# A Fourier-operator vision tower on one core: forward DFT along y in one 512-column pass per unit, both turns in a row, sixteen-tile convolution

## The edit

The convolution of layers 1 to 4 is written as sixteen 32x32 matmuls of 512 columns, one for each image quarter and tile, in place of eight 64x64 ones whose weights were block-diagonal over two images. The order of image quarters in PSUM changes with it, and the load of mixed modes follows. The forward DFT along y becomes one pass of 512 columns for the whole unit, its sixteen tiles walked along diagonals. Both turns write to buffers of their own and stand in a row on VectorE, with the copies of mixed modes between them. On TensorE the second convolution stands ahead of the last spread, and the DFT behind the first variance and the first inverse DFT along x. The first step of the statistics stands ahead of the last turn.

```diff
-    ht = sb("hturn", [P, 32, 2, C])
-    xsq = sb("xsq", [P, 2, 4 * CH])
-    xt = xsq[:, 0].rearrange("p (q b c k) -> p q b c k", b=2, c=8, k=32)
-    sq = xsq[:, 1].rearrange("p (a n) -> p a n", a=4)
+    turn = sb("turn", [P, 3, 4 * CH])
+    ht = turn[:, 0:2].rearrange("p i (x y c) -> p i y c x", x=32, y=2)
+    xt = turn[:, 1].rearrange("p (q b c k) -> p q b c k", b=2, c=8, k=32)
+    sq = turn[:, 2].rearrange("p (a n) -> p a n", a=4)
...
-    g1 = xsq.rearrange("p s (x n) -> p s x n", x=2)
-    g2 = ht[:].rearrange("p a b c -> p (a b c)").rearrange("p (s x n) -> p s x n", s=2, x=2)
+    g1 = turn[:, 1:3].rearrange("p s (x n) -> p s x n", x=2)
+    g2 = turn[:, 0].rearrange("p (s x n) -> p s x n", s=2, x=2)
...
-                    n = 8 * i + 2 * g + ip
+                    n = 8 * ip + 2 * g + i
...
         def pointwise(u, w):
...
-            for ip in range(2):
-                for r in range(2):
-                    for p in range(2):
-                        rows = slice(64 * r, 64 * r + (64 if k else 6))
-                        wt = (conv[rows, k - 1] if k else f0[rows]).rearrange("p a b -> p (a b)")
-                        m = mm(ps[64 * p:64 * p + 64, 2 * ip + r, :], wt, h[b][rows, g, 2 * ip + p, w, :],
-                               start=True, stop=(k == 0))
+            for n in range(16 if k else 0):
+                a, c = n % 4, (n + n // 4) % 4
+                rows = slice(32 * a, 32 * a + 32)
+                part = 32 * (c // 2 + c % 2 * 2)
+                mm(ps[part:part + 32, a // 2 + a % 2 * 2, :], conv[rows, k - 1, :], h[b][rows, g, c, w, :],
+                   start=True, stop=False)
+            for n in range(0 if k else 8):
+                ip, r, p = n // 4, n // 2 % 2, n % 2
+                rows = slice(64 * r, 64 * r + 6)
+                m = mm(ps[64 * p:64 * p + 64, 2 * ip + r, :], f0[rows].rearrange("p a b -> p (a b)"),
+                       h[b][rows, g, 2 * ip + p, w, :], start=True, stop=True)
...
-        def forward_y(u, ip):
+        def forward_y(u):
             f = forwards(u)
-            need(pe, ht_done, 2 * f + ip + 1)
+            need(pe, ht_done, 2 * f + 2)
             m = mixing(u + 1)
-            if m is not None and ip == 0:
+            if m is not None:
...
             for yh in range(2):
-                for quad in range(4):
-                    for cq in range(4):
-                        m = mm(ps[32 * cq:32 * cq + 32, 4 + quad, 256 * ip:256 * ip + 256],
-                               dft_y[32 * quad:32 * quad + 32, yh, :],
-                               ht[32 * quad:32 * quad + 32, :, yh, 8 * cq:8 * cq + 8].rearrange("p x c -> p c x"),
-                               start=(yh == 0), stop=(yh == 1))
+                for n in range(16):
+                    quad, cq = n % 4, (n + n // 4) % 4
+                    rows = slice(32 * quad, 32 * quad + 32)
+                    m = mm(ps[32 * cq:32 * cq + 32, 4 + quad, :], dft_y[rows, yh, :],
+                           ht[rows, :, yh, 8 * cq:8 * cq + 8, :], start=(yh == 0), stop=(yh == 1))
...
             if last:
-                for j in range(4):
+                for j in range(3):
                     spread(u - 1, j)
+            if now:
+                pointwise(u, 1)
+            if last:
+                spread(u - 1, 3)
             if m is not None:
                 mix(u, m, 0, 0)
                 mix(u, m, 0, 1)
-            if now:
-                pointwise(u, 1)
-                if stage(u)[0]:
-                    inverse_y(u, 1)
+            if now and stage(u)[0]:
+                inverse_y(u, 1)
             if m is not None:
                 mix(u, m, 1, 0)
                 mix(u, m, 1, 1)
-            if turning:
-                forward_y(u - 1, 0)
             if now:
                 variance(u, 0)
             if following:
                 inverse_x(u + 1, 0)
             if turning:
-                forward_y(u - 1, 1)
+                forward_y(u - 1)
...
         def turn_h(u, ip):
...
             need(dve, h_done, 2 * u + ip + 1)
-            need(dve, fy_mm, 2 * f + ip)
-            need(dve, m3_mm, 4 * heads(u))
-            v.transpose(ht[:].rearrange("p a b c -> p (a b c)"),
+            need(dve, fy_mm, f)
+            if ip == 0:
+                need(dve, m3_mm, 4 * heads(u))
+            else:
+                need(dve, fx_mm, f)
+                need(dve, m2_mm, 2 * NSTEP * heads(u))
+            v.transpose(turn[:, ip],
                         h[b][:, g, 2 * ip:2 * ip + 2].rearrange("p a w n -> p (a w n)")).then_inc(ht_done, 1)
...
-            if m is not None:
-                for t in range(2):
+            for t in range(2):
+                if turning:
+                    turn_h(u - 1, t)
+                if m is not None:
                     if fresh(m):
                         for i in range(4):
                             centred(m, 4 * t + i)
                     mix_copy(m, t)
-            if turning:
-                turn_h(u - 1, 0)
-                turn_h(u - 1, 1)
             if following:
                 turn_z(u + 1, 0)
...
+            if now:
+                first_statistic(u)
             if following:
                 turn_z(u + 1, 1)
```

More of the change, by code:

```diff
@@ L96, in constants @@
     row = np.arange(P)
-    own = (row[:, None] // C % 2 == np.arange(2)[None, :])
     own0 = (row[:, None] % 64 // 3 == np.arange(2)[None, :])
@@ L117, in constants @@
     out = dict(k_ident=np.eye(P), k_blk=np.kron(np.eye(IG), np.ones((C, 1))),
-               k_dft_y=dft_y, k_dft_x=dft_x, k_idft_x=idft_x, k_idft_y=idft_y, k_own=own, k_own0=own0,
+               k_dft_y=dft_y, k_dft_x=dft_x, k_idft_x=idft_x, k_idft_y=idft_y, k_own0=own0,
                k_centre=centre, k_ones_w=ones_w.reshape(P, 64), k_sel=sel.reshape(P, 2 * P), k_minus=minus,
@@ L229, in tokenizer @@
     warm = sb("warm", [P, 1])
-    g1 = xsq.rearrange("p s (x n) -> p s x n", x=2)
-    g2 = ht[:].rearrange("p a b c -> p (a b c)").rearrange("p (s x n) -> p s x n", s=2, x=2)
+    g1 = turn[:, 1:3].rearrange("p s (x n) -> p s x n", x=2)
+    g2 = turn[:, 0].rearrange("p (s x n) -> p s x n", s=2, x=2)
     dft_y, dft_x = sb("dft_y", [P, 2, 32]), sb("dft_x", [P, 2, 2, 2, KROWS])
     idft_x, idft_y = sb("idft_x", [P, 2, 2, S]), sb("idft_y", [P, S])
-    conv, f0 = sb("conv", [P, LAYERS, 2, C]), sb("f0", [P, 2, C])
+    conv, f0 = sb("conv", [P, LAYERS, C]), sb("f0", [P, 2, C])
     ones_w, minus = sb("ones_w", [P, 2, 32]), sb("minus", [P, 2])
@@ L246, in tokenizer @@
     f0_raw, conv_raw, cb_raw = raw[:, 512:544], raw[:, 544:672], raw[:, 672:677]
-    f3_raw, own, own0 = raw[:, 677:678], raw[:, 678:680], raw[:, 680:682]
+    f3_raw, own0 = raw[:, 677:678], raw[:, 680:682]
     f0_sum, conv_sum = raw[:, 682:683], raw[:, 683:687]
@@ L269, in tokenizer @@
     NST = 5
-    NSETUP = 24
+    NSETUP = 23
     NSTEP = 8
@@ L360, in _ @@
         views = [(sel_f, "k_sel"), (mask3, "k_mask3"), (centre, "k_centre"), (f0_raw, "l_fc0"), (conv_raw, "l_conv"),
-                 (cb_raw, "l_cb"), (f3_raw, "l_fc3"), (own, "k_own"), (own0, "k_own0")]
+                 (cb_raw, "l_cb"), (f3_raw, "l_fc3"), (own0, "k_own0")]
         assert len(consts) + len(views) == NSETUP
@@ L665, in _ @@
         s.then_inc(setup_v, 1)
[L666 to L669, removed]
+        v.tensor_copy(conv[:].rearrange("p l c -> p (l c)"), conv_raw).then_inc(setup_v, 1)
         need(dve, setup_mm, 1)
@@ L715, in turn_x @@
             f = forwards(u)
[L716 to L719, removed]
+            need(dve, fy_mm, f + 1)
+            v.transpose(turn[:, 1], ps[:, 4:8, :].rearrange("p a n -> p (a n)")
                         ).then_inc(xt_done, 1)
@@ L729, in turn_z, with first_statistic @@
                         ps[:, 2:4, :].rearrange("p i (n c) -> p i c n", c=16)).then_inc(zt_done, 1)
-        def statistics(u):
+        def first_statistic(u):
             need(dve, rs_done, u + 1)
@@ L734, in statistics @@
                                    ).then_inc(st_done, 1)
+        def statistics(u):
             need(dve, st_done, NST * u + 1)
@@ L852, in head @@
                     if j == 0:
-                        need(act, fy_mm, 2 * forwards(u))
+                        need(act, fy_mm, forwards(u))
                     need(act, m3_mm, 4 * hi + j // 2)
```

## The program it belongs to

```python
# x: (128, 64, 64, 3); sixteen-image batches in the original, independent per image
h = layer_norm(x @ fc0_w + fc0_b, ln0_g, ln0_b)              # 32 channels
for i in range(4):
    # keep 2 x 12 x-modes and 12 y-modes, mix channels per mode, transform back
    x1 = spectral_conv(h, w1r[i] + 1j * w1i[i], w2r[i] + 1j * w2i[i])
    x2 = einsum('bchw,oc->bohw', h, conv_w[i]) + conv_b[i]   # 1x1 convolution
    h = layer_norm(x1 + x2, ln_g[i], ln_b[i])
    if i < 3:
        h = gelu(h)
h = gelu(h @ fc1_w + fc1_b)                                  # 32 -> 128
h = gelu(h @ fc2_w + fc2_b)                                  # 128 -> 64
tokens = h @ fc3_w + fc3_b                                   # one value per pixel
# then one attention layer and one routed FFN over the tokens (not touched here)
```

## The kernel as it stood

| | |
|---|---|
| time, median of 3 runs | 5908.65 us (5886.66 to 5909.31) |
| profiled execution | 5913.13 us, span 5911.3 us |
| TensorE busy | 4685.9 us (79%), mean granted clock 0.834 |
| VectorE busy | 2992.9 us (51%) |
| ScalarE busy | 3195.3 us (54%) |
| GpSimd busy | 576.2 us (10%) |
| DMA | 365.62 MB, mean 62 GB/s |

### One profiled run, no edit

The page is one execution under the profiler, slowest core; times in us unless marked ns, Lnnn a source line. Parts: engine busy times, 40 slices in busy tenths (PEclk is TensorE's granted clock), DMA queues, the critical chain, the costliest instruction groups (busy, mean ns, idle before and its releaser), DMA issues. The chain is left out here.

```text
span 5911.3 us, 188419 instructions
## 1 busy us (share of the span) xinstructions
PE 4685.9 (79%) x88170; PEld 2115.1 (36%) x88170; DVE 2992.9 (51%) x2907; ACT 3195.3 (54%) x2497; POOL 576.2 (10%) x164
## 2 busy tenths in 40 slices
PE   6778777887888888777888887877888887866766
PEld 2334333222344443222344442222444432214555
DVE  6676765212766663114666662116666652126455
ACT  4445455666555556666555556675555566653222
POOL 1111110000111110001111110001111110000000
PEclk8788888898789989897888999887888998876555
DMA  2332332100333232000332331002223321002010
GB/s 44 125 113 80 108 89 76 53 7 6 82 93 94 77 114 62 11 5 18 103 88 77 112 85 50 9 4 60 82 77 109 84 71 38 4 12 84 22 32 14
DMA packets 372460, 365.62 MB, mean 62 GB/s; under 512 B 249086, under 2 KB 307838, under 8 KB 370302
## 3 DMA queue, kind: packets, MB, share of 16 engines
q1 hardware_dynamic: 371710, 353.94, 20.9%
HBM read 246.89 MB, written 106.95 MB: 60 GB/s over the span
## 5 line engine op out<-in xcount | busy, mean ns | idle before, releaser
L804 ACT ACTIVATE h<-ps,cb 128x2048 f32<-128x2048 f32 x320 | 631.3, 1973 | 859.7 <-PE ps L454 782.0
L792 POOL TENSOR_TENSOR xsq<-h 128x2048 f32<-128x2048 f32 x160 | 576.0, 3600 | 4618.6 <-ACT h L804 4618.6
L679 DVE TENSOR_TENSOR h<-ps,h 128x1024 f32<-128x1024 f32 x640 | 739.0, 1217 | 328.8 <-PE ps L471 328.8
L711 DVE STREAM_TRANSPOSE hturn<-h 128x2048 f32<-128x2048 f32 x256 | 590.5, 2307 | 459.0 <-issue 337.4
L816 ACT ACTIVATE h<-h,bet,gam 128x2048 f32<-128x2048 f32 x320 | 670.3, 2095 | 161.5 <-DVE h L679 161.5
L512 PE MATMUL ps<-hturn,dft_y 32*32 32x256 f32 x16384 | 617.5, 601 | 132.3 <-DVE hturn L711 115.0
L442 PE MATMUL ps<-h,conv 64*64 64x512 f32 x4096 | 655.2, 765 | 39.0 <-DVE tok L782 25.9
L454 PEld LDWEIGHTS ps<-idft_y,zturn 28*64 28x64 f32 x32768 | 518.5, 193 | 296.5 <-issue 296.3
L847 ACT ACTIVATE xsq<-ps,b 128x1024 f32<-128x1024 f32 x512 | 542.2, 1110 | 89.8 <-PE ps L573 81.4
L584 PE MATMUL ps<-xsq,f 128*64 128x512 f32 x2048 | 532.1, 643 | 60.3 <-ACT hturn L855 55.9
L454 PE MATMUL ps<-idft_y,zturn 28*64 28x64 f32 x32768 | 555.8, 283 | 17.7 <-issue 17.7
(11 more groups left out here) (151 smaller groups left out, 4213.7 us busy)
## 6 DMA issues: line engine op xcount, KB each, us to landing
mix_w<-scr_w SPq DMA_DIRECT2D x336, 384.0 KB, 4.7
scr_x<-xs SPq DMA_DIRECT2D x128, 288.0 KB, 3.7
xm<-scr_x SPq DMA_DIRECT2D x512, 72.0 KB, 2.2
scr_y<-ym SPq DMA_DIRECT2D x96, 384.0 KB, 6.4
yx<-scr_y SPq DMA_DIRECT2D x512, 72.0 KB
mix_w<-in_l_mix SPq DMA_DIRECT2D x48, 384.0 KB, 4.9
scr_w<-mix_w SPq DMA_DIRECT2D x48, 384.0 KB, 2.7
scr_p<-pos_s SPq DMA_DIRECT2D x8, 1024.0 KB, 3.9
```

The source lines that it names most:

```text
L679: v.tensor_tensor(hv, ps[:, 4 + 2 * (j % 2):6 + 2 * (j % 2), :], hv, ALU.mult).then_inc(z_done, 1)
L711: v.transpose(ht[:].rearrange("p a b c -> p (a b c)"), h[b][:, g, 2 * ip:2 * ip + 2].rearrange("p a w n -> p (a w n)")).then_inc(ht_done, 1)
L792: nc.gpsimd.tensor_tensor(sq, hv, hv, ALU.mult).then_inc(sq_half, 1)
L804: s.activation(h[b][:, g, :, w, :], ps[:, 0:4, :], ACT.Identity, bias=cb[:, k:k + 1]).then_inc(y_cp, 1)
```

## Measured

New time over old: 1.0134, so slower.

| | before | after |
|---|---|---|
| time, median | 5908.98 us (5886.66 to 5916.32, 4 runs) | 5987.95 us (5977.26 to 5990.85, 4 runs) |
| profiled span | 5911.3 us | 5988.7 us |
| TensorE busy | 4685.9 us | 4499.5 us |
| mean granted clock | 0.834 | 0.780 |

The ratio is 1.0134 (95% interval 1.0114 to 1.0153): 79 us slower, with 186 us less busy time on TensorE. The other engines' busy time moved by under 16 us.

A forecast was written before the change was run, and what follows sets the result against it. A chain through three engines, with none busy throughout, was taken to set each unit's period; 0.85 us less in each of 128 units, 109 us, gave 5800 us, 8 times in 10 between 5610 and 5930.

The forecast's parts named there:

- The convolution falls from 1.95 to about 1.1 us: Convolution half on TensorE: sixteen tiles run as freely as the variance matmuls' four, so 1.95 us becomes about 1.1.
- The chain runs through scaling, normalisation and second copy, as in one unit of the kernel before: Units feeding a transform: a chain through three engines, no engine busy throughout, sets the period, 23.26 us in one unit.
- One DFT pass takes about 4.0 us, two took 4.6: Forward DFT along y on TensorE: one pass about 4.0 us instead of two halves at 2.31 us each.
- Scaling ends 8.15 us and the copy 12.3 us into the unit: VectorE scaling ends at 8.15 us instead of 8.99; normalisation and copy out of PSUM at 12.3 instead of 13.1.
- Variance and inverse DFT take 1.9 us together, and idle stretches may cost clock, which a small gain in head units cancels: TensorE after the second copy: 1.9 us, then the DFT ends at 18.2; clock loss and head-unit gain assumed to cancel.
- The term that was set to zero: Clock lost through TensorE's idle stretches, taken as cancelled by a little gain in head units.
- 0.85 us in each of 128 units: Every unit that feeds a transform ends 0.85 us sooner, 109 us over the run.
- The way to the other side: Convolution stays near 2.0 us, late spread delays scaling 0.85 us, 0.9 us more per unit: 6025 us; slower given 0.15.

## Afterwards

### Why the prediction was wrong

The forecast was 5800 us, 0.85 us less in each of 128 units; measured were 5987.95 us, 79 us more than before. The main cause is the new order on TensorE, in two places. The last spread, put behind the second convolution, delays the fourth scaling: putting only that back took the changed kernel to 5899.84 us, 88 us less. And the wait that the first DFT half used to fill now leaves TensorE at half its clock for the work behind it: filling the wait with matmuls of constants, and nothing else, took the changed kernel to 5883.26 us, 105 us less. Both together, with half as much filler, so that it did not stand in the way, gave 5801.10 us, 187 us less. That this lies at the forecast does not bear out its sum, as two of the points below show: the unit it was read from was not a typical one, and units that mix gained what it did not count.

- *The convolution falls from 1.95 to about 1.1 us.* It did at the full clock, 1.15 us; 41 of the 76 second convolutions in units of layers 1 to 4 that do not mix modes ran below it, at a median of 2.01. Alone on the kernel before, it took 66 us off (5840.43 against 5906.22 us).
- *The chain runs through scaling, normalisation and second copy, as in one unit of the kernel before.* This failed for most units. In the unit that it was read from, the second convolution ran at the full clock; of the same 76 units of the kernel before, only 6 were so. In the other 70 it ran below it and took 3.54 us (median), and the second copy waited for TensorE, 1.68 us (median), not for the normalisation. So the short convolution had more to give than the 0.85 us of the forecast: alone it took 1.5 us off a unit of these layers (24.2 to 22.7), and the rest of the change lost that and more (24.8). The unit just before the one that was read, in the timeline of the kernel before (L442 is the convolution, L816 the normalisation, L454 the inverse DFT along y, L804 the copy):

```profile
2018.16 3.69 PE L442 MATMUL ps<-h,conv 64*64 64x512 f32 x16
2019.87 2.09 ACT L816 ACTIVATE h<-h,bet,gam 128x2048 f32<-128x2048 f32 x1 [0.17 <-DVE h L679]
2021.78 2.21 PE L454 MATMUL ps<-idft_y,zturn 28*64 28x64 f32 x128
2024.02 1.98 ACT L804 ACTIVATE h<-ps,cb 128x2048 f32<-128x2048 f32 x1 [2.07 <-PE ps L454]
```

- *One DFT pass takes about 4.0 us, two took 4.6.* The pass took 4.04 us. The 4.6 counted the second half twice; the first half of that unit took 3.12 us, and over the run two halves had a mean of 4.82 us (617.5 us for 128 pairs):

```profile
2046.37 3.12 PE L512 MATMUL ps<-hturn,dft_y 32*32 32x256 f32 x64
```

- *Scaling ends 8.15 us and the copy 12.3 us into the unit.* In one unit of layers 1 to 4 of the changed kernel, from 2049.73 us, they ended 8.2 and 12.2 us into it.
- *Variance and inverse DFT take 1.9 us together, and idle stretches may cost clock, which a small gain in head units cancels.* This step failed. TensorE idled for 3.13 us, and the two then took 3.36 us at a granted clock of 0.50, half the full one, in that unit, with the first variance at a median of 1.94 us over the 76 units of layers 1 to 4 without mixing (1.06 before), and head units gained nothing (+2 us in 30). The DFT ended 19.6 us into the unit instead of the forecast 18.2, later than before (about 19.1). The term that was set to zero was worth some 105 us, by what filling the wait gave back.
- *0.85 us in each of 128 units.* This failed too. In 28 of the 128 the convolution is that of layer 0, which keeps its eight matmuls, so the term had nothing to take off there, and the second one takes 3.69 us at the low clock. Standing ahead of the last spread, it held VectorE's fourth scaling back by 2.60 us; the period rose from 20.5 to 23.7 us, 59 us over 21 units, three quarters of the net loss.
- *The way to the other side was sixteen tiles that slow each other, a convolution of 2.0 us and a spread held back by it, for 6025 us.* The wait was the right one, the reason was not: sixteen tiles took 1.15 us at the full clock, and it was layer 0's old convolution and the low clock that made it long.
- *Not foreseen:* units that mix modes gained 3 us each at the median (35.2 to 32.2), 34 us in all. With the DFT in two passes again, the first ahead of the variance, that gain was gone (35.1 us), though the whole was faster (5831.73 us). So it comes with the single pass or its place; the two were not tried apart.

Less work on a busy engine need not be less time: TensorE had 186 us less to do and the kernel took 79 us longer, since part of what was moved had filled a wait.

### What to carry to other kernels

Before a sum is read from one unit, look whether that unit is typical: here it was one of 6 in 76. Before work is moved away from a wait, ask what the engine does there instead, and price what follows on TensorE at half the clock from rows at that clock in the same trace. Check a reordering against every kind of unit that the loop runs through: a piece of work that became short in most of them can still be long in the one that it did not touch. Filler matmuls show whether the clock is the cause, but they must end before the wait does at the low clock as well.

### What the runs showed of the hardware

The forward DFT along y hardly feels TensorE's clock. In the kernel before, a half of 256 columns took 2.31 us (median of 206 at a granted clock over 0.95) and 2.38 us (median of 41 at 0.55 or less); the single pass of 512 columns took 4.02 us (median of 32) and 4.08 us (median of 6) at the same two levels. 32 of the 256 halves took over 2.5 us, the 3.12 us above among them, and why is not shown. The variance matmuls, which read contiguous rows, go from 1.06 to 1.94 us, and the sixteen-tile convolution from 1.15 to 2.01. A layer-0 unit of the kernel before, in the timeline and by stretch (length, busy us and instructions of TensorE, its weight loads, VectorE, ScalarE and GpSimd, then the granted clock, the DMA share and GB/s):

```profile
1486.31 2.38 PE L512 MATMUL ps<-hturn,dft_y 32*32 32x256 f32 x64 [0.26 <-DVE hturn L711]
...
1488.62 1.94 PE L555 MATMUL ps<-xsq,ones_w 128*32 128x512 f32 x8
```

```profile
1486.30:1488.60 2.30, 2.29 (x64) 1.00 (x64) 0.00 (x0) 1.81 (x1) 0.00 (x0) 0.50 0.25 52
1488.60:1490.50 1.90, 1.90 (x14) 0.20 (x8) 1.71 (x1) 0.00 (x0) 0.00 (x0) 0.50 0.03 9
```

So something other than the array's clock sets most of its time; sixteen tiles at once do not, since the convolution with as many took 1.15 us for 32 instructions of 512 contiguous columns, and the single pass 4.02 for 64. What differs is that the DFT reads single values 256 bytes apart; that this is the reason was not tried. The Trainium skill, SBUF — State Buffer, Door 1: The DMA port swizzle, says of SBUF that each access which crosses to a new line pays a penalty. The 2.31 us agree with that, and no run here takes the stride away.
